# Layer-norm epsilon and negated mean moved from GpSimd to VectorE, and two jobs swapped in the sync engine's order

## What was changed

The sum of variance and epsilon, and the product of mean and -1, are computed by VectorE as `tensor_scalar` with a constant, the first for the ffn's norm behind head 4 and both for the attention's norm behind head 8; GpSimd only raises to the power -0.5 and makes the product `mr1`. The constants `eps` and `minus_one` are gone. The sync engine does the "rows" job (the row of maxima, and an input load `xa` or `xr`) ahead of "parts".

```diff
 DVE_AT = {"st2_0": 2, "aggr2": 3, "st1_0": 6, "st1_1": 6, "aggr1": 7, "x2_0": 10, "x2_1": 10,
-          "recip": 12, "x1": 14}
+          "recip": 12, "x1": 14, "ve2": 4, "ve1": 8}
...
-SP_ORDER = ["stacks", "sums", "parts", "rows", "reciprocals"]
+SP_ORDER = ["stacks", "sums", "rows", "parts", "reciprocals"]
...
                     if n.has(-3):
-                        reach(pool, aggr2, n, 1, -2)
+                        reach(pool, ve2_ok, n, 1, -2)
                         reach(pool, x2_ok, n, 1, -3)
                     if n.has(6):
-                        reach(pool, aggr1, n, 1, 7)
+                        reach(pool, ve1_ok, n, 1, 7)
                         reach(pool, xn_ok, n, 1, 6)
-                    nc.gpsimd.tensor_tensor(ve[:, both], mv[:, both, 1], eps[:, both], ALU.add).then_inc(ve_ok, 1)
-                    reach(pool, ve_ok, n, 1, 7)
                     nc.gpsimd.tensor_tensor(rstd[:, both], ve[:, both], half_neg[:, both], ALU.pow).then_inc(rstd_ok, 1)
                     if n.has(6):
-                        nc.gpsimd.tensor_tensor(nm1[:, :], mv[:, TT:2 * TT, 0], minus_one[:, :], ALU.mult
-                                                ).then_inc(nm1_ok, 1)
                         reach(pool, rstd_ok, n, 1, 7)
-                        reach(pool, nm1_ok, n, 1, 7)
                         nc.gpsimd.tensor_tensor(mr1[:, :], nm1[:, :], rstd[:, TT:2 * TT], ALU.mult).then_inc(mr1_ok, 1)
...
                     if h == DVE_AT["aggr1"] and n.has(6):
                         variance(TT, aggr1)
+                    if h == DVE_AT["ve1"] and n.has(6):
+
+                        reach(dve, aggr1, n, 1, 7)
+                        nc.vector.tensor_scalar(nm1[:, :], mv[:, TT:2 * TT, 0], -1.0, None, ALU.mult)
+                        nc.vector.tensor_scalar(ve[:, TT:2 * TT], mv[:, TT:2 * TT, 1], LN_EPS, None, ALU.add
+                                                ).then_inc(ve1_ok, 1)
+                    if h == DVE_AT["ve2"] and n.has(-3):
+
+                        reach(dve, aggr2, n, 1, -2)
+                        nc.vector.tensor_scalar(ve[:, 0:TT], mv[:, 0:TT, 1], LN_EPS, None, ALU.add).then_inc(ve2_ok, 1)
```

More of the change, by code:

```diff
@@ L155, in build @@
         half_neg = sb("half_neg", [128, 2 * TT])
-        eps = sb("eps", [128, 2 * TT])
-        minus_one = sb("minus_one", [128, TT])
         averages = sb("averages", [128, 128])
@@ L220, in build @@
         stats1, stats2, mr1_ok, xn_ok = sem("stats1"), sem("stats2"), sem("mr1_ok"), sem("xn_ok")
-        ve_ok, nm1_ok, rstd_ok = sem("ve_ok"), sem("nm1_ok"), sem("rstd_ok")
+        ve1_ok, ve2_ok, rstd_ok = sem("ve1_ok"), sem("ve2_ok"), sem("rstd_ok")
         xnT_ps, xnT_ok = sem("xnT_ps"), sem("xnT_ok")
@@ L260, in build @@
         N_CONST = 16 * (len(PACKS) - 1)
-        N_FIXED = 6
+        N_FIXED = 4
         FILLS = 32
@@ L389, in _ @@
         def _(pool):
-            fixed = [(half_neg[:, :], -0.5), (eps[:, :], LN_EPS), (minus_one[:, :], -1.0), (averages[:, :], 1.0 / C),
+            fixed = [(half_neg[:, :], -0.5), (averages[:, :], 1.0 / C),
                      (mxp[:, :, :], 0.0), (none[:, :, :], 0.0)]
```

## The program it belongs to

```python
def _layernorm(x, axis=-1, eps=1e-05):
    m = jnp.mean(x, axis=axis, keepdims=True)
    v = jnp.var(x, axis=axis, keepdims=True)
    return (x - m) / jnp.sqrt(v + eps)
...
x = x + attention_a(_layernorm(x))   # with rotary embedding of q and k
x = x + ffn(_layernorm(x))           # one 128x128 product with a low-rank addition, no activation
x = x + attention_b(_layernorm(x))   # ternary weights, no rotary embedding
x = x + ffn(_layernorm(x))           # the same weights as above
```

## Where the time went without the edit

| what | value |
|---|---|
| median of 3 runs | 1013.96 us (1013.14 to 1022.62) |
| profiled execution, its own time | 1022.92 us |
| its span | 1021.1 us |
| PE (matmul) busy | 966.4 us, 95% |
| ACT (ScalarE) busy | 848.1 us, 83% |
| DVE (VectorE) busy | 822.2 us, 81% |
| POOL (GpSimd) busy | 727.8 us, 71% |
| DMA queue with all transfers, share of 16 engines | 53.1% |
| chain that ended last: PE / DMA / sync engine's queue | 61% / 16% / 13% |

### Profiler output for the unedited kernel

One profiled execution on the slowest core, in us unless ns is written; L12 is line 12 of the kernel. 1 busy time (PEld: TensorE's weight loads), 2 busy tenths in 40 slices (PEclk: granted clock), 3 DMA queues, 4 the chain that ended last, 5 costly groups with the idle time before them and its releaser, 6 DMA issues.

```text
span 1021.1 us, 30865 instructions
## 1 busy us (share of the span) xinstructions
PE 966.4 (95%) x9612; PEld 637.8 (62%) x9612; DVE 822.2 (81%) x1820; ACT 848.1 (83%) x1858; POOL 727.8 (71%) x991
## 2 busy tenths in 40 slices
PE   2799999999999999999999999999999999999994
PEld 1356666666666666666666666566666666666652
DVE  6677888888888888888888888788888888888842
ACT  4369999999999999998888888788888888887781
POOL 7777999999999999997555655655665566556243
PEclk9999999999999999999999999999999999999996
DMA  4545555555654555565556556556555655565411
GB/s 135 156 132 149 138 151 168 155 148 148 171 155 145 152 158 155 143 168 160 145 153 166 142 148 171 145 146 163 149 155 143 172 157 152 148 163 146 106 47 54
DMA packets 145346, 149.53 MB, mean 146 GB/s; under 512 B 26894, under 2 KB 127374, under 8 KB 135998
## 3 DMA queue, kind: packets, MB, share of 16 engines
q1 hardware_dynamic: 145262, 148.48, 53.1%
HBM read 111.74 MB, written 34.64 MB: 143 GB/s over the span
## 4 chain that ended last, share of the span: by engine, by line
PE 61%; DMA 16%; SPq 13%; issue 4%; DVE 3%; ACT 2%; POOL 1%; DVEq 0%; ACTq 0%; POOLq 0%
PE ps_st L740 17%; PE ps_pv L772 17%; PE ps_mx L759 15%; DMA rs<-o_sb 8%; SPq L344 4%; DMA scale_dram<-rinv 3%; PE ps_small L831 2%; PE ps_small L800 2%; SPq L363 2%; SPq L308 2%; PE ps_small L823 2%; SPq L376 2%; PE ps_small L817 2%; DVE mx L651 2%; DMA qs<-mrow 2%
## 5 line engine op out<-in xcount | busy, mean ns | idle before, releaser
L651 DVE TENSOR_REDUCE mx<-ps_mx 128x2 f32<-128x512 f32 x1024 | 667.9, 683 | 126.1 <-PE ps_mx L759 118.4
L519 ACT ACTIVATE pt<-ps_st 128x512 f32<-128x512 f32 x1024 | 582.9, 596 | 112.5 <-PE ps_st L740 106.8
L759 PE MATMUL ps_mx<-ks,qs 100*128 100x256 bf16 x2048 | 400.3, 277 | 7.8 <-DVE mx L651 5.9
L740 PE MATMUL ps_st<-qs,ks 102*128 102x256 bf16 x2048 | 393.4, 274 | 7.3 <-DMA qs<-mrow 4.5
L772 PE MATMUL ps_pv<-pt,vpad 128*32 128x256 f32 x4096 | 274.7, 386 | 0.8 <-ACT pt L519 0.5
L740 PEld LDWEIGHTS ps_st<-qs,ks 102*128 102x128 bf16 x2048 | 172.3, 97 | 149.9 <-issue 88.2
L759 PEld LDWEIGHTS ps_mx<-ks,qs 100*128 100x128 bf16 x2048 | 189.6, 99 | 65.6 <-DVE mx L651 28.8
L461 POOL TENSOR_TENSOR x1b<-x,pack_rows 128x256 f32<-128x256 f32 x64 | 46.7, 729 | 184.6 <-DVE x L676 153.8
L772 PEld LDWEIGHTS ps_pv<-pt,vpad 128*32 128x32 f32 x4096 | 107.2, 109 | 99.3 <-issue 39.3
L435 POOL TENSOR_TENSOR ctxw<-o_sb,rb 128x512 f32<-128x512 f32 x64 | 81.5, 1273 | 17.2 <-DMA rb<-scale_dram 17.1
L411 POOL TENSOR_TENSOR part<-rest,part 128x512 bf16<-128x512 f32 x62 | 71.8, 1159 | 4.9
(11 more groups left out here) (80 smaller groups left out, 1014.9 us busy)
## 6 DMA issues: line engine op xcount, KB each, us to landing
qs<-q_dram SPq DMA_DIRECT2D x63, 576.0 KB
ks<-k_dram SPq DMA_DIRECT2D x189, 192.0 KB
rb<-scale_dram SPq DMA_DIRECT2D x128, 128.0 KB
q_dram<-part SPq DMA_DIRECT2D x64, 192.0 KB
k_dram<-part SPq DMA_DIRECT2D x192, 64.0 KB
xa<-in_x SPq DMA_DIRECT2D x16, 256.0 KB, 3.0
xr<-in_x SPq DMA_DIRECT2D x16, 256.0 KB, 3.4
rs<-o_sb SPq DMA_DIRECT2D x256, 4.0 KB
```

The source lines that it names most:

```text
L519: nc.scalar.activation(pt[:, u, h % 4], ps_st[:, ST_BANK[h]], ACT.Exp, scale=float(D) ** -0.5).then_inc(exp_ok, 1)
L651: nc.vector.tensor_reduce(mx[:, n.ring(2, 2), :, h], ps_mx[:, h % 2], AX, ALU.max, negate=True).then_inc(mx_ok, 1)
L740: last = mm(ps_st[:, ST_BANK[h], s], ks[0:KALL, r, h, s * 128:s * 128 + 128], qs[0:KALL, r, h, :], start=True, stop=True)
L759: last = mm(ps_mx[:, h % 2, i], qs[0:KMAX, r, h, i * 128:i * 128 + 128], ks[0:KMAX, r, h, :], start=True, stop=True)
```

## A guess before measuring

The prediction took TensorE to bound the kernel, busy for 966.4 us of a span of 1021.1 us. Its terms summed as 1014.0 - 4.5 + 3 = 1012.5 us, with a range of 1003 to 1021 us.

## On the chip

The edit cost 1.5% of the run time.

The changed kernel takes 1030.9 us (median of 4 runs, 1025.78 to 1034.63) against 1015.86 us for the kernel before in the same comparison. The ratio is 1.0150, with a 95% interval of 1.0107 to 1.0193: slower by some 15 us. That lies outside the forecast range of 1003 to 1021 us.

What follows compares the result with a forecast made beforehand.

Steps and rivals of the forecast that it cites:

- the price of the new order: Sync engine's queue: parts issued about 1 us later should still land before the stacks are read; nothing gained or lost.
- The saving of 4.5 us: TensorE's wait for the row of maxima ahead of its first key-major scores should go: minus 4.5 us.
- The 3 us added for VectorE's three operations: At most 0.48 us a step, 31 us in all, mostly fitting VectorE's idle time; a tenth added to TensorE's waits.
- The way to the other side: VectorE late for its banks in most steps, half of 31 us passing to TensorE: 1025 us; slower by over 1%: 0.12.

## Afterwards

### Why the prediction was wrong

The forecast was 1012.5 us, no change within 1%; the kernel took 1030.9 us, 1.5% more than before.

**The main cause of the slowdown is the 256 KB input load, which the new order of the sync engine's jobs starts about 2.5 us earlier, close behind the loads of the stacks and the small gathers of the row sums (`rs`).** With the order of the jobs changed and nothing else, the kernel took 1026.76 us, 1.0124 of before. With only the row of maxima moved ahead of the parts the ratio was 0.9991, so the load's place alone makes 0.0133, some 14 us. With the order changed but each load cut to 64 KB the ratio was 0.9989. With only the load moved ahead it was 1.0275; there the row of maxima is issued 1.7 us later as well.

**The step that failed** is the price of the new order: the prediction said that the parts are issued about 1 us later and that "nothing is gained or lost there", and counted for the rest only the saved wait for the 16 KB row of maxima. About the parts it was right: they came 1.4 us later, and with the row alone ahead, or with both ahead and the load cut, no time was lost. But the same job also brings an input load forward, sixteen times the size of the row, for which an engine waits only twice in the whole run. That load had no term in the sum and measured some 14 us. Issued early, it lands in 4.5 and 5.0 us where it took 3.2 and 3.3 us behind the parts, so it runs while other transfers are in flight, and the small transfers that engines do wait for come later: the last of the four `rs` gathers landed 5.30 us (median) after its issue in place of 4.74 us. VectorE's wait for the row sums was 51.1 us with the load ahead and 22.2 us with it behind. In VectorE's program the row maxima stand behind the reciprocal that needs `rs`, and TensorE waits for their bank: 9.1 us against 4.4 us on matmuls, 40.7 us against 26.4 us on weight loads, and nearly all that is added falls within 3.5 us behind a reciprocal. In the chain that ended last the gathers had 8% of the span before the change, so they could be seen to matter; they had 20% with the load ahead, 6% with it behind and 2% with it ahead but cut to 64 KB. A little in each step is enough: 14 us over 64 steps is 0.22 us each.

How far each of these waits carries the time is read from the traces and was not isolated by a run of its own. The two traces are 9.2 us apart; TensorE's idle time grows by 4.9 us, of which the matmuls' wait for the maxima is 4.7 us, and the rest stands in its busy time (968.7 against 964.3 us), which isn't explained. Where the row of maxima stood behind the load and the parts, the cost came out in another wait: TensorE waited 21.9 us for that row, and the wait for the row sums hardly rose (34.2 us against 32.0 us before). What is shown is that a load of that size at that place costs; which small transfer pays depends on what is issued behind it.

**The saving of 4.5 us**, TensorE's wait for the row of maxima, was right in its mechanism and too large. The wait is gone from the trace of every kernel with the row ahead of the parts, but with the row alone ahead the ratio was 0.9991 (0.9968 to 1.0014), a gain of at most some 3 us. The wait had been read from a profiled execution of 1022.92 us, slower than the median of 1013.96 us; in the trace of the kernel with the old order and only VectorE's part changed it was 2.4 us.

**The 3 us added for VectorE's three operations** held, though not as it was reasoned. One added operation was bounded by 0.16 us; the sum behind head 4 took 0.665 us on average and the negated mean 0.213 us, since they are held until a GpSimd operation ends, and VectorE's busy time rose by 39.5 us where the bound was 31 us. Still with VectorE's part alone the kernel took 1017.47 us, a ratio of 1.0032 and so about 3 us: VectorE had idle time in which the hold passed. With the sum behind head 4 written as a reduction, which was never held (0.147 us), and the new order kept, the kernel took 1032.86 us, no faster. That a tenth of the added work would reach TensorE was a guess, and that it came out near is luck.

**The way to the other side**, VectorE late for its banks so that half of its added work passes to TensorE, gave 1025 us. That came near the measured time by another cause: VectorE was late for its banks indeed, but it was so with no work added at all, behind a transfer.

### What to carry to other kernels

When a job moves ahead in a queue, list everything it issues with its bytes, and ask of each transfer what it now runs beside; the gain of one small urgent transfer doesn't pay for a large one that isn't urgent. Don't issue a large load with slack right behind the small transfers that an engine waits for: here, with the load issued 1.3 us behind them in place of 3.9 us, the kernel took some 14 us more. Move the small one alone. And when the trace shows a striking anomaly, here an instruction four times too long, undo the parts of the change one by one before believing it: this one was real and cost next to nothing.

### What the runs showed of the hardware

A `tensor_scalar` of 128x2 float32 on VectorE took 0.16 us when no GpSimd operation ran beside it, and when one of 0.25 to 1.27 us was running it ended 0.02 to 0.03 us behind that one, up to 1.12 us in all (59 of 64). A `tensor_reduce` of the same two results at the same place took 0.143 to 0.158 us every time, though 62 of 64 began while a GpSimd operation was running.

A transfer issued behind another on the same queue can delay it: the four `rs` gathers of 4 KB were issued before the load, and still the last of them landed 5.30 us (median) after its issue when 256 KB followed 1.31 us behind, and 4.74 us after it when the load came 3.88 us behind. With 64 KB at the near place it was 4.92 us. Bytes behind the gathers aren't alike: in the kernel before, the parts, 384 KB in four stores, begin 0.52 us behind them, and they land after 4.91 us. The Trainium skill, page "DMA: Bandwidth & Descriptors", section "Two DMAs through the same engine are not ordered", says that descriptors in one queue of a DMA engine start in order but are pipelined. These runs are in line with that; they don't show how the delay comes about inside the DMA engines.
